# Four column tiles of 32 for TensorE's products in a first attention, and weight loads in pieces over it

## The chip, the cores and the metric

One Trainium2 chip, all eight cores, one program on each. Every core has its own 256 of the 2048 query rows and all 1601 context rows; the cores do not talk to each other. The metric is the device time of one execution in microseconds, that of the slowest core.

## The reference, cut to what matters

```python
x = x + tanh(g_xattn[0]) * L0_xattn(layernorm(x), ctx)   # 16 heads of 16, ALiBi bias, Wq, Wkv, Wo
x = x + tanh(g_ffn[0])   * L0_ffn(layernorm(x))          # both operands quantised to 6 bits, x @ W.T + b
x = x + tanh(g_xattn[1]) * L1_xattn(layernorm(x), ctx)   # 16 heads of 64, no bias
x = x + tanh(g_ffn[1])   * L1_ffn(layernorm(x))          # 8 experts, the best 2 of each token

# an attention: softmax(q @ k.T * scale + bias) @ v, heads side by side, @ Wo
# the bias of the first: -slope[head] * abs(key position - query position - (1601 - 2048))
```

`x` is 2048 x 256, `ctx` 1601 x 256, everything f32.

## The kernel before, in words

Five engines run one instruction list each, in order, and wait on semaphores that the lists set by hand; there is no planner. Keys are in 13 tiles of 128 (`KT`, the last with 65), a core's queries in two of 128 (`NT`). A product that needs f32 precision in f16 is made from two halves of each operand (`split_product`, three products for each 128 of depth).

*The helper `tiled`* cuts a product by output rows (the weights' columns): with `wide=P` it is one product of 128 columns of weights, with 64 or 32 it is two or four of that many, each with its own weights in its own columns of the array, each reading the same moving operand and writing its own 64 or 32 partitions of one bank. Its products are all on line 1147.

*First attention* (`attention(0)` on TensorE, ScalarE and VectorE): four iterations (`n`) of four heads, two heads to a pair `p`. An iteration has 26 units (`u`): 13 key tiles times two pairs. For each unit TensorE makes one `score` (keys by queries, 512 columns: two heads by 256 queries; key tiles 0 and 1, in which a key may stand on either side of a query, as blocks of 128 with added correction products with `IDP` and `XTAB`), ScalarE takes its exponent into `PB` (line 641), and after every second unit TensorE makes two `weigh` (line 1376: values by exponents, f32, 256 columns, each head in its own 32 columns of the array). `score` waits for the exponent two scores back (two banks), `weigh` comes two to three scores late. Between them TensorE makes for the next iteration the products of `chunk` (queries by 400 keys), of which VectorE takes the row maxima (line 879); there are 32 in an iteration, spread by hand over units 0 to 19, with four banks. Then `turn_maxima` turns the maxima into rows, which ScalarE writes into the queries (line 615). `denominators`, `output` and `queries0` of later pairs also go between the units, at fixed places; in the last iteration so do the keys of pair 0 of the second attention (`keys1`, at units 13, 16, 19, 22).

*Before it*: keys of the first attention (`keys0`), split into halves and stacked by transfers on SyncE's queue (`stack`), queries of pairs 0 and 1, then the 32 chunks of iteration 0 with values and queries of pairs 2 and 3 between them (list `BETWEEN`); TensorE waits for the first stacked keys before the first chunk.

*Between the attentions*: keys and values of pairs 0 to 2 of the second attention, the small feed-forward layer (`turn`, the bias products of line 1506, the products of line 1511), two layer norms (list `CHAIN`), then the first 16 chunks of the second attention with further keys, queries and values (list `AMONG`). The second attention has one pair to an iteration, and every product in it is 64 wide. Only there (`p >= AHEAD`, 3) are keys, values and queries made inside the attention.

*SyncE's queue* issues all large transfers in order. The second attention's weights `W1S` (keys' and values'), `WO0`, `FW`, `WQ1`, `WO1` stand behind all stacked keys. VectorE turns `W1S` to f16 (`w1_to_high`, iteration 0, units 22 to 25) and GpSimd makes the second half (lines 465 and 467), after the query remainders of its list.

Of the kernel before, what the change touches and what calls it, by code (L numbers as in the profile page):

```python
# [12 lines left out]
TC = T // CORES  # L13
P = 128
# [75 lines left out]
def program(nc, a, out):  # L90
# [5 lines left out]
    with es:  # L96
# [183 lines left out]
        BETWEEN = [("v", 0), ("v", 1), ("v", 2), ("v", 3), ("q", 2), ("v", 4), ("v", 5), ("v", 6), ("v", 7), ("v", 8),  # L280
# [3 lines left out]
        FW_SLOT, FWT_SLOT = 9, 24  # L284
        K1_SLOTS = {13: 0, 16: 1, 19: 2, 22: 3}
# [53 lines left out]
        def _(sp):  # L339
# [12 lines left out]
            load(BO[:, :], a["bo0"], bo_loaded)  # L352
            load(FFB_ROW[:, :], a["ffn_b"], ffb_loaded)
# [164 lines left out]
        def _(act):  # L518
# [188 lines left out]
            queries0_high(1)  # L707
            nc.scalar.activation(GATE[:, :], GRAW, ACT.Tanh).then_inc(gates, 1)
# [48 lines left out]
        def _(dve):  # L757
# [78 lines left out]
            def w1_to_high(v, k):  # L836
                dve.wait_ge(w1_loaded[v], 16)
# [128 lines left out]
            def attention(l):  # L966
                L = LS[l]
                for n in range(L.iters):
                    for u in range(L.units):
# [23 lines left out]
                        if l == 0 and n == 0 and u >= L.turn_at:  # L993
                            w1_to_high(*divmod(u - L.turn_at, KC))
# [144 lines left out]
        def _(pe):  # L1139
# [47 lines left out]
            def queries0(p):  # L1187
# [11 lines left out]
                for k in range(KC):  # L1199
                    last = tiled(P, o, WQ0[:, k, cols], YT[:, k, :], MAXROW, start=k == 0, stop=k == KC - 1)  # L1200
                last.then_inc(q0_mm, 1)

            def values0(t):
# [6 lines left out]
                if t >= 3:  # L1210
                    pe.wait_ge(v0_evac, t - 2)
                split_product(v0_bank(t)[:, 0:E], [lambda k, X_=X_: X_[:, k, t * P:t * P + P] for X_ in (CTH, CTL)],
                              [lambda k, W=W: W[:, 1, k, :] for W in (W0H, W0L)], rows=-(-kr // 32) * 32, wide=P).then_inc(v0_mm, 1)

            def keys1(p, c, third=None):
# [5 lines left out]
                                     only=None if third is None else range(2 * third, 2 * third + 2), wide=64 if p else P)  # L1221
# [3 lines left out]
            def values1(p, i, tiles=None):  # L1225
# [3 lines left out]
                for t in tiles or range(*VTILES[i]):  # L1229
# [3 lines left out]
                                         [lambda k, W=W: W[:, 1, k, cols] for W in (W1H, W1L)], wide=64)  # L1233
# [490 lines left out]
```

## Time and profile before

| | |
|---|---|
| median of 3 runs | 417.6 us (417.38 to 418.62) |
| the profiled execution | 417.3 us; span of the slowest core 415.3 |
| spans of the eight cores | 414.7, 415.0, 415.2, 413.8, 414.3, 415.3, 413.5, 414.6 us |
| mean granted clock of TensorE | 0.992, 0.991, 0.992, 0.996, 0.992, 0.992, 0.996, 0.996 |
| busy | TensorE 94%, its weight loads 67%, VectorE 76%, ScalarE 61%, GpSimd 40% |
| first chunks | 24.35 to 42.9 us |
| first attention, iterations 0 to 3 | 42.9 to 66.1, to 92.2, to 116.9, to 141.3 |
| between the attentions | 141.3 to 183.7 |
| second attention and experts | 183.7 to 412.6 |

Times in the rows below are us from the start of the span. PE is TensorE, PEld its weight loads, DVE VectorE, ACT ScalarE, POOL GpSimd. Products are pipelined: a record lasts longer than the product keeps the array, so records overlap, and the distance between starts tells the rate. A group of equal products stands in one row with its count. In the chain of waits each piece is followed back from the end of the run to what released it; "issue" is time in which an engine waited for nothing that the profile shows.

### The profile page before, as it was taken

What the parts mean: (1) busy time and instruction counts of PE and PEld (TensorE: products, weight loads), DVE (VectorE), ACT (ScalarE), POOL (GpSimd) and SP (SyncE); (2) the same over time, 40 slices, a digit from 0 to 9 for tenths busy, and PEclk for the clock granted to TensorE, in tenths of its full rate; (3) what the DMA queues carried; (4) which work ended last, traced back from release to release, by engine and by line L of the source; (5) the groups of instructions that cost most, each with busy time, mean ns of one, the idle gap of its engine ahead of it and who ended that gap; (6) DMA issues with size and microseconds to landing.
All of it is one profiled execution on the core that took longest, in us unless ns stands there. A gap on an engine that the chain in (4) does not pass through costs nothing.

```text
span 415.3 us, 11545 instructions; the slowest of 8 cores (413.5 to 415.3 us)
## 1 busy us (share of the span) xinstructions
PE 390.0 (94%) x4822; PEld 279.7 (67%) x4822; DVE 315.4 (76%) x607; ACT 254.0 (61%) x477; POOL 165.3 (40%) x162
## 2 busy tenths in 40 slices
PE   5989899999999999889999999999999988899997
PEld 5566544434433586556888888788888756588886
DVE  4889697949927586887988978789787989756443
ACT  2763767586597644767667767677675665315442
POOL 2331310059940400329765654657646694000000
PEclk9899999999999998999999999999999999999999
DMA  7949920000000100510311213122031420000000
GB/s 182 204 104 233 284 101 2 2 1 3 2 0 2 41 3 5 140 42 2 103 41 47 70 30 105 41 79 65 3 103 43 123 82 2 0 2 2 2 2 26
DMA packets 14629, 24.11 MB, mean 58 GB/s; under 512 B 1211, under 2 KB 9788, under 8 KB 14564
## 3 DMA queue, kind: packets, MB, share of 16 engines
q1 hardware_dynamic: 14161, 23.09, 20.5%
q8 instruction: 38, 0.62, 0.6%
q10 hardware_dynamic: 416, 0.28, 0.5%
q14 instruction: 14, 0.11, 0.1%
HBM read 17.37 MB, written 0.26 MB: 42 GB/s over the span
## 4 chain that ended last, share of the span: by engine, by line
PE 62%; DVE 26%; issue 4%; ACT 4%; DMA 3%; SPq 0%; POOL 0%; ACTq 0%; DVEq 0%; POOLq 0%
PE bank L1147 47%; PE bank L1376 12%; DVE MX L879 10%; DVE R L860 3%; DVE REC L902 3%; ACT PB L641 2%; DMA U<-ctx_t 2%; PE bank L1153 2%; DMA U<-W1H 1%; DVE U L951 1%; DVE WQ L951 1%; DVE ACC L936 1%; DVE ACC L964 1%; DVE W1H L951 1%; DVE U L860 1%
## 5 line engine op out<-in xcount | busy, mean ns | idle before, releaser
L879 DVE TENSOR_REDUCE MX<-bank 128x1 f32<-128x400 f32 (+1 forms) x256 | 132.8, 563 | 37.1 <-PE bank L1147 36.1
L641 ACT ACTIVATE PB<-bank 128x512 f32<-128x512 f32 (+1 forms) x208 | 120.9, 596 | 50.4 <-PE bank L1147 48.0
L513 POOL TENSOR_TENSOR ACC<-ACC,PB 128x512 f32<-128x512 f32 (+1 forms) x77 | 107.0, 1390 | 60.1 <-DVE ACC L936 31.9
L1147 PE MATMUL bank<-U 109*128 109x128 f16 (+4 forms) x328 | 65.0, 301 | 5.6 <-ACT PB L641 1.9
L1147 PEld LDWEIGHTS bank<-U 109*128 109x128 f16 x328 | 26.8, 97 | 38.9 <-ACT PB L641 20.5
L1376 PE MATMUL bank<-PB,U 128*32 128x256 f32 (+2 forms) x520 | 47.7, 389 | 0.1
L1376 PE MATMUL bank<-PB,R 128*64 128x256 f32 (+1 forms) x312 | 41.7, 380 | 0.0
L1147 PE MATMUL bank<-QA,R 128*64 128x256 f16 x312 | 39.7, 273 | 0.8 <-ACT PB L641 0.5
L1147 PE MATMUL bank<-QB,R 128*64 128x256 f16 x312 | 39.6, 272 | 0.0
L1147 PE MATMUL bank<-W1H,CTH 128*64 128x128 f16 x416 | 36.8, 219 | 0.0
L1147 PE MATMUL bank<-W1L,CTH 128*64 128x128 f16 x416 | 36.7, 219 | 0.0
L1147 PE MATMUL bank<-W1H,CTL 128*64 128x128 f16 x416 | 36.7, 219 | 0.0
L860 DVE SCALAR_TENSOR_TENSOR R<-bank,R 64x400 f16<-64x400 f32 (+1 forms) x48 | 27.6, 575 | 9.6 <-ACT R L575 8.4
L1147 PE MATMUL bank<-R,QA 128*64 128x401 f16 (+1 forms) x192 | 30.9, 338 | 2.5 <-DVE QA L871 1.1
L902 DVE RECIPROCAL REC<-bank 128x64 f32<-128x64 f32 x48 | 24.8, 537 | 10.3 <-PE bank L1147 9.1
L575 ACT ACTIVATE R<-bank 64x400 f16<-64x400 f32 (+1 forms) x48 | 24.0, 499 | 8.7 <-PE bank L1147 8.1
L754 ACT ACTIVATE PB<-bank 128x512 f32<-128x512 f32 (+1 forms) x32 | 17.0, 604 | 17.7 <-PE bank L1147 17.7
L1376 PEld LDWEIGHTS bank<-PB,U 128*32 128x32 f32 (+2 forms) x520 | 16.3, 113 | 16.8 <-issue 10.8
L1376 PEld LDWEIGHTS bank<-PB,R 128*64 128x64 f32 (+1 forms) x312 | 23.9, 137 | 5.4 <-ACT PB L641 0.3
L592 ACT ACTIVATE R<-bank 128x512 f32<-128x512 f32 (+1 forms) x24 | 12.1, 514 | 23.0 <-PE bank L1147 23.0
L1147 PEld LDWEIGHTS bank<-W1H,CTH 128*64 128x64 f16 x416 | 24.9, 110 | 1.0 <-issue 0.7
L1147 PEld LDWEIGHTS bank<-W1L,CTH 128*64 128x64 f16 x416 | 24.8, 110 | 0.8
(189 smaller groups left out, 765.1 us busy)
## 6 DMA issues: line engine op xcount, KB each, us to landing
S<-w SPq DMA_DIRECT2D x14, 512.0 KB, 5.6
R<-R SPq DMA_DIRECT2D x12, 200.1 KB, 3.3
U<-W1H SPq DMA_DIRECT2D x6, 200.1 KB, 4.2
U<-ctx_t SPq DMA_DIRECT2D x3, 400.0 KB, 9.6
R<-wk SPq DMA_DIRECT2D x1, 1024.0 KB, 8.7
R<-wv SPq DMA_DIRECT2D x1, 1024.0 KB, 11.1
WQ<-wq SPq DMA_DIRECT2D x1, 1024.0 KB, 14.3
WO<-wo SPq DMA_DIRECT2D x1, 1024.0 KB, 16.4
```

Source lines behind the costliest of these rows:

```text
L513: nc.gpsimd.tensor_tensor(out=ACC[0:kr, n % 2, :], in0=ACC[0:kr, n % 2, :], in1=PB[0:kr, s % PR, :], op=ALU.add).then_inc(p_added, 1)
L575: nc.scalar.activation(KAB[s][rows, 0, j, c0:c0 + w], bank[rows, 0:w], ACT.Copy, scale=1 / WSCALE).then_inc(kv_hi, 1)
L592: nc.scalar.activation(V1[p % RING][0:kr, t0:t1, :], bank[0:kr, 0:(t1 - t0) * P].rearrange("p (t c) -> p t c", c=P), ACT.Copy, scale=1 / W ...
L641: nc.scalar.activation(PB[0:kr, s % PR, :], SBANK[s % 2][0:kr, :], ACT.Exp, scale=L.scale).then_inc(exp_done[l], 1)
L754: nc.scalar.activation(to[:, half], BANK[i % 4][:, :], ACT.Gelu, scale=1 / WSCALE).then_inc(done, 1)
L860: nc.vector.scalar_tensor_tensor(out=KAB[s][rows, 1, j, c0:c0 + w], in0=bank[rows, 0:w], scalar=1 / WSCALE, in1=KAB[s][rows, 0, j, c0:c0 + ...
L879: nc.vector.tensor_reduce(MX[:, i, qt, ch:ch + 1], MBANK[l][c % len(MBANK[l])][:, 0:w], axis=AX.X, op=ALU.max).then_inc(mx_reduced[l], 1)
L902: nc.vector.reciprocal(REC[:, at], EBANK[:, at]).then_inc(rec_done[l], 1)
L951: nc.vector.scalar_tensor_tensor(out=EW[e][1][:, half], in0=estage[e][:, half], scalar=WSCALE, in1=EW[e][0][:, half], op0=ALU.mult, op1=AL ...
L1147: last = mm(o[at:to], lhs[:, at:to], rhs, **flags)
L1153: mm(bank[:, 0:P], IDF[:, :], IDF[:, :], start=True, stop=True)
L1376: last = mm(OBANK[rows, 0:TC], v, PB[0:kr, s % PR, TC * j:TC * j + TC], start=t == 0, stop=t == KT - 1)
```

## The change

The products of the first attention, and the queries and values ahead of it, are cut into tiles of 32 (the keys ahead of it, `keys0`, stay whole). Pairs 0 to 2 of the second attention, made before it begins, get whole products (pair 0's keys, made inside the first attention, tiles of 32). The queries of pair 2 move from the list `BETWEEN` to before the first chunk. The biases `BO` and `FFB_ROW` are loaded after the first stacked keys. The second attention's weights are loaded in ten pieces, each after a given number of scores, and `w1_to_high` moves from iteration 0 to iteration 1.

```diff
-        BETWEEN = [("v", 0), ("v", 1), ("v", 2), ("v", 3), ("q", 2), ("v", 4), ("v", 5), ("v", 6), ("v", 7), ("v", 8),
+        BETWEEN = [("v", 0), ("v", 1), ("v", 2), ("v", 3), ("v", 4), ("v", 5), ("v", 6), ("v", 7), ("v", 8),
...
+        SPREAD = 6
...
-            load(BO[:, :], a["bo0"], bo_loaded)
-            load(FFB_ROW[:, :], a["ffn_b"], ffb_loaded)
...
             stack(0, slice(half, C), stacked[0])
+            load(BO[:, :], a["bo0"], bo_loaded)
+            load(FFB_ROW[:, :], a["ffn_b"], ffb_loaded)
             for n in range(1, L0.iters):
                 stack(n, slice(0, C), stacked[n])
-            load(W1S[:, 0], a["wk1"].rearrange("(k p) n -> p k n", p=P), w1_loaded[0])
-            load(W1S[:, 1], a["wv1"].rearrange("(k p) n -> p k n", p=P), w1_loaded[1])
-            load(WO0[:, :, :], a["wo0"].rearrange("(n p) e -> p n e", p=P), wo_loaded[0])
-            load(FW[:, :, :], a["ffn_w"].rearrange("(i p) e -> p i e", p=P), fw_loaded)
-            load(WQ1[:, :, :], a["wq1"].rearrange("(k p) n -> p k n", p=P), wq1_loaded)
-            load(WO1[:, :, :], a["wo1"].rearrange("(n p) e -> p n e", p=P), wo_loaded[1])
+
+            kp = lambda name, k: a[name].rearrange("(k p) n -> p k n", p=P)[:, k]
+            pieces = [(W1S[:, v, k], kp(("wk1", "wv1")[v], k), w1_loaded[v]) for v in range(2) for k in range(KC)]
+            pieces[1:1] = [(WO0[:, :, :], a["wo0"].rearrange("(n p) e -> p n e", p=P), wo_loaded[0])]
+            pieces += [(FW[:, :, :], a["ffn_w"].rearrange("(i p) e -> p i e", p=P), fw_loaded)]
+            pieces += [(WQ1[:, k], kp("wq1", k), wq1_loaded) for k in range(KC)]
+            half = PAIRS // 2
+            pieces += [(WO1[:, half * i:half * i + half], a["wo1"].rearrange("(n p) e -> p n e", p=P)[:, half * i:half * i + half],
+                        wo_loaded[1]) for i in range(2)]
+            for i, piece in enumerate(pieces):
+                sp.wait_ge(scored[0], SPREAD * i + 1)
+                load(*piece)
...
             queries0_high(1)
+            for j in range(2):
+                queries0_full(2, j)
...
-                        if l == 0 and n == 0 and u >= L.turn_at:
+                        if l == 0 and n == 1 and u >= L.turn_at:
                             w1_to_high(*divmod(u - L.turn_at, KC))
...
-                    last = tiled(P, o, WQ0[:, k, cols], YT[:, k, :], MAXROW, start=k == 0, stop=k == KC - 1)
+                    last = tiled(32, o, WQ0[:, k, cols], YT[:, k, :], MAXROW, start=k == 0, stop=k == KC - 1)
...
-                              [lambda k, W=W: W[:, 1, k, :] for W in (W0H, W0L)], rows=-(-kr // 32) * 32, wide=P).then_inc(v0_mm, 1)
+                              [lambda k, W=W: W[:, 1, k, :] for W in (W0H, W0L)], rows=-(-kr // 32) * 32, wide=32).then_inc(v0_mm, 1)
...
-                                     only=None if third is None else range(2 * third, 2 * third + 2), wide=64 if p else P)
+                                     only=None if third is None else range(2 * third, 2 * third + 2), wide=64 if p >= AHEAD else P if p else 32)
...
-                                         [lambda k, W=W: W[:, 1, k, cols] for W in (W1H, W1L)], wide=64)
+                                         [lambda k, W=W: W[:, 1, k, cols] for W in (W1H, W1L)], wide=64 if p >= AHEAD else P,
+                                         rows=P if p >= AHEAD else kr)
...
-                    last = tiled(64, query_bank(p)[:, 0:TC], WQ1[:, k, p * P:p * P + P], YT[:, k, :], start=k == 0, stop=k == KC - 1)
+                    last = tiled(64 if p >= AHEAD else P, query_bank(p)[:, 0:TC], WQ1[:, k, p * P:p * P + P], YT[:, k, :], start=k == 0, stop=k == KC - 1)
...
-                        tiled(P, o[:, own], QP[0:TERMS, p, at], KP[0:TERMS, p, own], start=True, stop=False)
+                        tiled(32, o[:, own], QP[0:TERMS, p, at], KP[0:TERMS, p, own], start=True, stop=False)
...
-                    last = tiled(64, o[:, 0:w], QA[:, s, at], KAB[s][:, 0, j, c0:c0 + w], start=True, stop=True)
+                    last = tiled(64 if n else P, o[:, 0:w], QA[:, s, at], KAB[s][:, 0, j, c0:c0 + w], start=True, stop=True)
...
-                        last = tiled(P, o[:, :], KP[0:TERMS, p, kt], QP[0:TERMS, p, :], start=True, stop=True)
+                        last = tiled(32, o[:, :], KP[0:TERMS, p, kt], QP[0:TERMS, p, :], rows, start=True, stop=True)
...
             for s in K0_PARTS[2]:
                 keys0(s)
+            queries0(2)
```

In `chunk` and `score` the other products of the first attention change in the same way, from `P` to 32, and so do those of `turn_maxima`, `denominators` and `output`. The waits on `w1_loaded`, `wq1_loaded` and `wo_loaded[1]` count two pieces each in place of one.

## Rows read from the trace of the kernel before

**Rows 1.** The page, chain that ended last: share of the span by engine.
```profile
PE 62%; DVE 26%; issue 4%; ACT 4%; DMA 3%; SPq 0%; POOL 0%; ACTq 0%; DVEq 0%; POOLq 0%
```

**Rows 2.** The chain by line, in 42.8:66.1, 66.1:92.2, 92.2:117 and 116.9:139.7.
```profile
by line: PE bank L1147 62.4%; PE bank L1376 24.7%; ACT PB L641 4.8%; issue 4.5%; ACT ACC L534 2.4%; ACT U L615 1.3%; ACTq L632 0.1%
...
by line: PE bank L1147 49.4%; PE bank L1376 19.9%; DVE MX L879 9.6%; DVE REC L902 6.1%; ACT PB L641 4.7%; issue 4.4%; ACT ACC L534 2.2%; DVE OO L913 1.6%; DVE OO L909 1.3%; ACT U L615 1.1%; ACTq L632 0.1%
...
by line: PE bank L1147 43.3%; PE bank L1376 18.7%; DVE MX L879 14.1%; DVE REC L902 6.4%; ACT PB L641 4.8%; issue 4.6%; DVE OO L913 3.1%; DVE X L927 3.0%; DVE OO L909 1.4%; ACT U L615 1.2%; ACTq L632 0.1%
...
by line: PE bank L1147 45.1%; PE bank L1376 24.2%; ACT PB L641 13.5%; issue 11.2%; ACT R L575 5.4%; PE bank L1171 1.9%; ACTq L632 0.3%
```

**Rows 3.** Timeline of TensorE, first attention: start us, us, engine, line, operation.
```profile
61.45 0.64 PE L1376 MATMUL bank<-PB,U 128*32 128x256 f32 x8
62.02 0.60 PE L1147 MATMUL bank<-U 109*128 109x512 f16 x2
62.56 0.42 PE L1376 MATMUL bank<-PB,U 128*32 128x256 f32 x4
```

**Rows 4.** Timeline of TensorE, second attention.
```profile
184.85 0.34 PE L1147 MATMUL bank<-R,QA 128*64 128x400 f16 x2
185.02 1.03 PE L1376 MATMUL bank<-PB,R 128*64 128x256 f32 x8
185.88 0.28 PE L1147 MATMUL bank<-QA,R 128*64 128x256 f16 x2
```

**Rows 5.** Timeline of TensorE, second attention: value products of 128 columns, width 64.
```profile
215.63 0.25 PE L1147 MATMUL bank<-W1H,CTH 128*64 128x128 f16 x2
215.69 0.25 PE L1147 MATMUL bank<-W1L,CTH 128*64 128x128 f16 x2
```

**Rows 6.** Timeline of TensorE's weight loads, first attention.
```profile
61.45 0.16 PEld L1376 LDWEIGHTS bank<-PB,U 128*32 128x32 f32 x8 [0.23 <-ACT PB L641]
```

**Rows 7.** Busy time by stretch: its length, then PE, PEld, DVE, ACT, POOL.
```profile
57.10:62.50 5.40, 5.40 (x47) 2.03 (x45) 5.38 (x12) 3.43 (x7) 1.15 (x1) 1.00 0.00 0
...
77.10:83.60 6.50, 6.50 (x53) 3.36 (x54) 5.99 (x12) 3.03 (x6) 0.00 (x0) 1.00 0.01 3
...
102.50:113.90 11.40, 10.94 (x91) 4.38 (x89) 10.88 (x23) 6.32 (x12) 10.73 (x17) 1.00 0.01 1
...
128.30:139.70 11.40, 11.10 (x93) 4.09 (x92) 6.14 (x11) 9.86 (x20) 0.56 (x1) 1.00 0.00 0
```

**Rows 8.** Groups of TensorE's products in 42.9:141.3, forms together and apart.
```profile
L1147 PE MATMUL bank<-U 109*128 109x512 f16 (+4 forms) x284 | 56.4, 303 | 3.6 <-ACT PB L641 1.9 <-ACT U L615 0.8 <-DVE MX L879 0.3
L1376 PE MATMUL bank<-PB,U 128*32 128x256 f32 (+1 forms) x416 | 33.7, 391 | 0.1
...
L1147 PE MATMUL bank<-U 109*128 109x128 f16 x100 | 14.4, 220 | 2.9 <-ACT PB L641 1.9 <-ACT U L615 0.8
```

**Rows 9.** The first chunks: TensorE's timeline, the maxima, VectorE's timeline later.
```profile
24.35 0.22 PE L1147 MATMUL bank<-U 109*128 109x128 f16 x1 [1.63 <-DMA U<-W1H]
...
29.07 1.05 PE L1147 MATMUL bank<-YT,R 128*96 128x256 f32 x4
...
L879 DVE TENSOR_REDUCE MX<-bank x32: 562/566/575, 24.8 to 40.9; 128x1 f32<-128x400 f32 x24, 128x1 f32<-128x401 f32 x8
...
57.12 5.87 DVE L879 TENSOR_REDUCE MX<-bank 128x1 f32<-128x401 f32 x12
```

**Rows 10.** The chain's transfer of stacked keys, and its stretch (last column GB/s).
```profile
19.29 4.82 DMA U<-W1H
...
18.00:24.30 6.30, 4.72 (x26) 2.81 (x24) 4.18 (x7) 5.31 (x11) 3.97 (x3) 1.00 0.62 103
```

**Rows 11.** Timeline of GpSimd: the split's first step.
```profile
90.81 0.41 POOL L465 TENSOR_SCALAR R<-R 128x256 f32<-128x256 f32 x1
```

**Rows 12.** Between the attentions: a piece of the chain, and its stretch.
```profile
158.75 2.89 PE bank L1511 x8
...
158.80:161.70 2.90, 2.90 (x10) 2.16 (x12) 2.02 (x5) 1.00 (x2) 0.00 (x0) 0.68 0.00 0
```

More of the change, by code:

```diff
@@ L1292, in chunk @@
                         own = slice(P * qt, after)
-                        tiled(P, o[:, own], QP[0:TERMS, p, at], KP[0:TERMS, p, own], start=True, stop=False)
-                        tiled(P, o[:, own], XTAB[:, qt, j, :], IDP[:, p, :], start=False, stop=True)
+                        tiled(32, o[:, own], QP[0:TERMS, p, at], KP[0:TERMS, p, own], start=True, stop=False)
+                        tiled(32, o[:, own], XTAB[:, qt, j, :], IDP[:, p, :], start=False, stop=True)
                         if qt:
-                            tiled(P, o[:, 0:P * qt], QP[0:TERMS, p, at], KP[0:TERMS, p, 0:P * qt], start=True, stop=True)
-                    last = tiled(P, o[:, after:w], QP[0:TERMS, p, at], KP[0:TERMS, p, c0 + after:c0 + w], start=True, stop=True)
+                            tiled(32, o[:, 0:P * qt], QP[0:TERMS, p, at], KP[0:TERMS, p, 0:P * qt], start=True, stop=True)
+                    last = tiled(32, o[:, after:w], QP[0:TERMS, p, at], KP[0:TERMS, p, c0 + after:c0 + w], start=True, stop=True)
                 else:
@@ L1317, in turn_maxima @@
                         at = TC * j + P * i
-                        last = tiled((P, 64)[l], EBANK[:, at:at + P], MS[:, j, i, :], IDH[:, :], 64, start=True, stop=True)
+                        last = tiled((32, 64)[l], EBANK[:, at:at + P], MS[:, j, i, :], IDH[:, :], 64, start=True, stop=True)
                 last.then_inc(m_turned[l], 1)
@@ L1340, in score @@
                             own = block % NT == t
[L1341 removed]
+                            last = tiled(32, o[:, cols], KP[0:TERMS, p, kt], QP[0:TERMS, p, cols], start=True, stop=not own)
                             if own:
[L1343 removed]
+                                last = tiled(32, o[:, cols], IDP[:, p, :], XTAB[:, t, j, :], start=False, stop=j > 0)
                             if own and j == 0:
[L1345 removed]
+                                last = tiled(32, o[:, cols], IDP[:, p, :], XTAB[:, t, 2, :], start=False, stop=True)
                     else:
[L1347 removed]
+                        last = tiled(32, o[:, :], KP[0:TERMS, p, kt], QP[0:TERMS, p, :], rows, start=True, stop=True)
                 else:
@@ L1385, in denominators @@
                     pe.wait_ge(osb_done[l], n + 1)
-                    last = tiled(P, EBANK[:, 0:TC], SEL[:, :], OO[:, 0, :], start=True, stop=True)
+                    last = tiled(32, EBANK[:, 0:TC], SEL[:, :], OO[:, 0, :], start=True, stop=True)
                 else:
@@ L1405, in output @@
                     o = SBANK[i][:, 0:E] if last_iter else EBANK[:, E * i:E * i + E]
-                    last = tiled((P, 64)[l], o, OO[:, 1, P * i:P * i + P], (WO0, WO1)[l][:, n, :], start=True, stop=True)
+                    last = tiled((32, 64)[l], o, OO[:, 1, P * i:P * i + P], (WO0, WO1)[l][:, n, :], start=True, stop=True)
                     if i == NT - 1 or last_iter:
```

9 lines of the change are left out of this document (3 added, 6 removed).

## Prediction

> **What bounds the kernel now.** Five views, in this order. The chain of waits of the whole run [rows 1] comes first: TensorE holds most of it, VectorE a quarter, so the question is what TensorE does with its time. The same chain cut to the four iterations of the first attention [rows 2] shows two lines for TensorE: the products of the helper (line 1147) and `weigh` (line 1376), which alone is 24.7, 19.9, 18.7 and 24.2% of the four. In the timeline of TensorE [rows 3] one looks not at the durations but at the distance from one start to the next: `weigh` begins at 61.45, the next product at 62.02, so the group costs 0.57 us; two whole 512-column products follow, and the next `weigh` begins 0.54 later. The same view of the second attention [rows 4], where all products have one width (64), gives what such work costs without a change of width: 0.86 us for eight f32 products in two column tiles, so 0.215 for each pair, and 0.17 for a pair of 400 columns. Fourth comes the table of busy time by stretch [rows 7], for which engine is next in line where TensorE gets faster. Last are the views of VectorE, GpSimd and the transfers round the moved work [rows 9 to 11].
>
> **What a change of width costs.** A `weigh` group of the first attention is eight f32 products in four tiles of 32: two rounds of 0.215, 0.43 us. It takes 0.57 [rows 3], so 0.14 is lost after it. The two 512-column products ahead of the next group take 0.54 instead of 0.43 (0.215 each, by the same rate), so 0.11 is lost there too. At 185.02 f16 products of 64 go over into f32 ones of 64 and back with nothing lost on either side [rows 4]: it is the width and not the type. A group loses 0.24 us (0.14 plus 0.11, less 0.01 by which a product that waits starts late anyway).
>
> **The first attention.** Everything in it becomes tiles of 32, so these losses go. There are 52 groups (416 products, eight each [rows 8]). On the chain lie 10, 9, 8 and 9 of them, 36: the shares say so (24.7% of 23.3 us is 5.8, ten times 0.57; 19.9% of 26.1, 18.7% of 24.8 and 24.2% of 22.8 likewise) [rows 2]. 36 x 0.24 = 8.6 us would be the gain if nothing else came due. What comes due [rows 7]:
> 57.1 to 62.5, three groups on the chain: VectorE is busy with chunk maxima for 5.38 of 5.40 us. Nothing to gain, -0.7.
> 77.1 to 83.6, three groups: VectorE 5.99 of 6.50, so 0.5 is free of 0.7 and I take 0.4, -0.3.
> 102.5 to 113.9, four groups: VectorE 10.88 of 11.40, 0.5 free of 0.96, -0.5.
> 128.3 to 139.7, four groups: ScalarE 9.86 of 11.40, exponents and key copies in a fixed order; I take half of 0.96, -0.5.
> 6.6 us are left. Elsewhere the loop from exponent to score to exponent closes in behind TensorE; I take a quarter off the 22 groups there (5.3 us), -1.3. That leaves 5.3 us.
>
> **What the tiles cost.** A whole 128-wide product becomes four loads and four products. No row shows f16 in tiles of 32; the nearest are f16 in tiles of 64 and f32 in tiles of 32. In the first, two loads and two products of 128 columns follow each other every 0.055 us [rows 5], which is the rate of one whole product. In the second the eight loads of a group all lie in its first 0.16 us [rows 6], the last four while the first round of products streams. So I take streaming as unchanged and price only the ends. A group lasts 0.64 us from first start to last end [rows 3]; a product of this size 0.38 (1.03 less three rounds of 0.215 [rows 4]), and 0.215 + 0.38 = 0.60, so 0.04 is for four tiles that start one behind the other and for a load that shows where it could not go ahead. I take 0.03 over a whole product, each time the chain leaves TensorE for another engine, some 26 times in the first attention: 0.8 us. Bounds: 0, if these ends hide, and the load's part (about 0.027) for every product, which is the first rival. Net gain of the first attention: 4.5 us.
>
> The Trainium skill, page "TensorE: Matmul & The Clock Gate", Part 3, "The mechanism", says that a load overlaps a running product only where the row group differs, and column tiles share all their rows. By that rule the loads of each product would stand between products, as in the first rival. The trace does not agree: the pairs of 64, which share their rows too, keep 0.055 us [rows 5].
>
> **Third pair of queries, and biases later.** `queries0(2)` moves from among the first chunks to before them, where TensorE waits 1.63 us for the stacked keys [rows 9]; its four products take 4 x 0.215 = 0.86 and fit. ScalarE's two copies of it move with it, ahead of the first value copies, for which TensorE waits three products later: hidden; without that cover TensorE would wait about their length, a us. The 32 maxima of this stage start from 24.8 to 40.9, 16.1 us for 31 steps, where twelve elsewhere take 5.87 us, 0.48 a step (less the last one's 0.57): 31 x 0.48 = 14.9 [rows 9]. The 1.2 us of holes are what can be won; TensorE, 0.86 ahead, fills most. Moving `BO` (131 KB) off the queue ahead of the stacked keys, the last of which landed at 24.11, lets these land earlier, up to 1.3 us at the 103 GB/s of that stretch [rows 10]; VectorE is not free for the first maximum before 24.8, so it only helps TensorE to run ahead. Two new changes of width, around queries 0 and 1, cost 0.1. Sum: 0.9 us, bounds 0.3 and 1.2.
>
> **Loads in pieces.** One piece goes out for every six scores, the last at score 55, in the third iteration; all are waited for later (keys' and values' weights at unit 22 of the second iteration, `WO1` in the second attention). The stretch in which they are moved now shows no longer maxima or products than the next, so nothing is gained. `w1_to_high` moves an iteration on, again behind that iteration's last maxima on VectorE. GpSimd's split follows it; it began at 90.81 [rows 11], held back by the query remainders ahead of it, and the first piece will be ready about then. Price 0. If it came late, the cover is that pair 0's keys, which need the split, come 13 units into the fourth iteration (from 116.9): 26 us after 90.8 for it to end.
>
> **Whole products for pairs 0 to 2.** A 64-wide pair and a whole product take the same time. What goes are changes of width on the chain between the attentions, before and after line 1511 [rows 12] and behind the last turn, 4 x 0.1. New are two around the turn of the maxima before the second attention, 0.2. Net 0.2, bounds 0 and 0.6.
>
> **Sum.** 4.5 + 0.9 + 0.2 = 5.6, and 0.5 more for what the chain of the first attention shows as issue (4.4 to 11.2% [rows 2]), part of which follows a change of width: 6.1 us. The profiled execution took 417.3 us (span 415.3 and 2.0 around it), 0.3 below the median of the runs. 417.3 - 6.1 = 411.2 us.
>
> **Rivals.**
> *Loads or issue do not keep up with four tiles (slower).* Place: every product of the first attention and of the stage before it, some 560 (284 of the largest group [rows 8], the rest by the same list). At 0.027 us of shown load each that is 15 us, two thirds of it on the chain: 10 us, 421 us in all. The same would come if four instructions in 0.055 us [rows 5] were the most that issue: a product of 128 columns would take 0.11 instead of 0.057, some 170 of them in the attention (100 of one kind [rows 8]), 9 us, 420 us. It decides from 0.016 us a product on (6.1 over two thirds of 560). For it: no row of f16 in 32. Against it: rows 5 and 6.
> *The others take it all (no change).* Only the 0.9 of the first stage and some tenths remain, 416.5 us. For it: 5.38 of 5.40 [rows 7]. Against it: TensorE and issue hold 92% of the first iteration's chain [rows 2].
> *TensorE alone is the bound.* All 52 groups, 12.5 us, less 0.8, plus 1.1: 404.5 us. Against it: rows 7.
> *The clock.* From 158.8 to 161.7 TensorE's granted clock was 0.68 [rows 12], part of it at the lower level of 1.2 GHz, after a stretch with the one-row products of line 1506. Without the fall these 2.9 us of products would take 1 us less: 410.2 us. It changes no sign.
>
> **Chances.** Forecast (407 to 415.5) 0.72; TensorE alone (under 407) 0.06; no change 0.09; slower 0.11; the rest lies between. A measurement of this kernel tells 0.3% (1.25 us) from no change. Faster 0.80, same 0.09, slower 0.11. The range, 406.8 to 416.0, goes from the 8.6 + 1.2 + 0.6 of the upper bounds to where little but the first stage gains.
>
> **What would show it.** Right: `weigh` to next product 0.43 to 0.45 in the first attention, 512-column products 0.215 apart in four tiles; the iterations shorter by 1 to 1.7 us each, the third least; VectorE without holes from 25 to 41 us; GpSimd's split from about 89 us. Wrong: four-tile products further apart than 0.23, or iterations as long as before with VectorE or ScalarE in TensorE's place.

## The result, and the profile after

The changed kernel takes 413.89 us (median of 5 runs, 413.21 to 415.32) against 417.6 us: ratio 0.9911, interval 0.989 to 0.9932, so 0.9% or 3.7 us faster. 411.2 was forecast, 2.7 us less, inside the range given. The profiled execution took 413.28 us, its slowest core's span is 411.5.

The page's chain by engine answers to [rows 1]; below it are TensorE's busy line, whose last number counts the products, and the queue that carries the engines' instructions: packets, MB and share of the transfer engines.

```profile
PE 57%; DVE 29%; issue 6%; ACT 5%; DMA 2%; POOL 0%; SPq 0%; ACTq 0%; DVEq 0%; POOLq 0%
```

```profile
PE 382.5 (93%) x6180; PEld 285.6 (69%) x6180; DVE 316.8 (77%) x607; ACT 253.1 (62%) x477; POOL 166.3 (40%) x162
...
q8 instruction: 49, 0.80, 0.8%
```

Before, there were 4822 products and as many loads, and 38 packets on that queue: 2716 instructions and 11 packets of 16 KB more, some 247 instructions for each packet.

TensorE's timeline in the first attention, core 0 [rows 3]:

```profile
50.64 0.40 PE L1156 MATMUL bank<-U 109*32 109x512 f16 x4 [0.36 <-ACT PB L648]
50.86 0.61 PE L1386 MATMUL bank<-PB,U 128*32 128x256 f32 x8
51.30 1.07 PE L1156 MATMUL bank<-U 109*32 109x512 f16 x20
```

From the start of a 512-column product in four tiles to the `weigh` behind it are 0.22 us, from there to the next product 0.44, where it was 0.57: both changes of width are gone, and four tiles stream like one (0.22 us against 0.215).

The chain by line in the four iterations, 44.8:67.1, 67.1:92, 92:116.6 and 116.6:136.9 [rows 2], and the busy time of the same stretches [rows 7]:

```profile
by line: DVE MX L888 35.9%; PE bank L1156 32.4%; issue 12.1%; ACT PB L648 7.8%; ACT ACC L541 4.8%; PE bank L1386 3.9%; ACT U L622 2.8%; DVE MS L904 0.9%; ACTq L639 0.1%
...
by line: PE bank L1156 35.6%; ACT PB L648 15.3%; issue 14.4%; DVE MX L888 9.7%; PE bank L1386 9.2%; DVE REC L911 6.7%; ACT ACC L541 5.4%; ACT U L622 2.5%; DVE OO L922 1.7%; DVE OO L918 1.4%; ACTq L639 0.4%
...
by line: DVE MX L888 35.8%; PE bank L1156 24.2%; issue 11.5%; ACT PB L648 7.4%; DVE REC L911 6.8%; PE bank L1386 5.3%; DVE OO L922 3.2%; DVE X L936 3.0%; ACT U L622 2.6%; DVE OO L918 2.0%; DVE MS L904 0.8%; ACTq L639 0.1%
...
by line: PE bank L1156 40.1%; ACT PB L648 23.5%; PE bank L1386 15.4%; issue 14.6%; ACT R L582 6.0%; PE bank L1180 2.9%; ACTq L639 0.4%
```

```profile
44.80:67.10 22.30, 21.20 (x550) 12.91 (x538) 17.06 (x35) 17.65 (x32) 4.01 (x5) 1.00 0.36 112
67.10:92.00 24.90, 23.25 (x566) 13.39 (x566) 22.91 (x44) 17.91 (x35) 5.81 (x7) 1.00 0.27 84
92.00:116.60 24.60, 21.67 (x526) 11.79 (x526) 19.77 (x41) 16.51 (x30) 23.12 (x37) 1.00 0.08 25
116.60:136.90 20.30, 19.55 (x398) 9.87 (x398) 12.28 (x24) 17.86 (x35) 2.46 (x3) 1.00 0.01 2
```

`weigh` has shrunk from a fifth or a quarter of each chain to 4 to 15%; VectorE's maxima are first in the first and third iterations, ScalarE's exponents come up in the second and fourth. TensorE is no longer busy throughout.

VectorE in the first chunks [rows 9], and GpSimd's split [rows 11]:

```profile
26.29 4.90 DVE L888 TENSOR_REDUCE MX<-bank 128x1 f32<-128x401 f32 x10
31.38 4.12 DVE L888 TENSOR_REDUCE MX<-bank 128x1 f32<-128x401 f32 x8 [0.19 <-PE bank L1156]
35.76 6.94 DVE L888 TENSOR_REDUCE MX<-bank 128x1 f32<-128x400 f32 x14 [0.27 <-PE bank L1156]
...
89.97 0.73 POOL L472 TENSOR_SCALAR R<-R 128x256 f32<-128x256 f32 x1
```

The ten maxima of the first row follow each other every 0.48 us, the eight of the next every 0.51, the last fourteen every 0.49, with a hole before each of the two later rows. From the first start to the last it is 15.8 us, where it was 16.1 and 14.9 was hoped for.

What is new are stalls of TensorE in the middle of a group, with nothing to wait for. Core 0, third iteration, timeline and then waits (total, times, longest):

```profile
93.31 0.29 PE L1156 MATMUL bank<-U 109*32 109x128 f16 x8
93.43 0.29 PE L1156 MATMUL bank<-XTAB,IDP 128*32 128x128 f16 x8
...
93.77 0.23 PE L1156 MATMUL bank<-IDP,XTAB 128*32 128x128 f16 x2
94.46 0.23 PE L1156 MATMUL bank<-IDP,XTAB 128*32 128x128 f16 x2 [0.46 <-issue]
...
PE bank L1156 <- issue: 1.0, 2, 0.6
```

Two of the four tiles of one product start at 93.77, the other two 0.69 later. Every core has one to four such stalls in the first attention, at the same few products, a start 0.3 to 1.3 us after the last.

Where the time went is best read from stages, cut at the starts of VectorE's first maximum and of ScalarE's exponents; medians over the eight cores of one profiled execution, in us. The iterations repeat to some hundredths where no stall falls into them, so small differences show here that the whole time cannot tell. The start of the program (to the first maximum, 23.5 to 26.7 us on single cores before the tiles of 64 below) scatters most and is left out; from the second attention's first exponent to its last all kernels agree within 0.2 us by their medians. The profiled execution of queries_biases_alone fell in a slower state on two cores, which shows in the stretches behind its fourth iteration alone and which the medians leave out. The first column scatters too: whole_alone and pieces_alone do that stage as the kernel before does, and stand at 18.23 and 18.68 to its 18.69, with 18.18 on the fastest core of each.

| kernel | first chunks | it. 0 | it. 1 | it. 2 | it. 3 | to second attention | after last exponent |
|---|---|---|---|---|---|---|---|
| before | 18.69 | 23.67 | 26.13 | 24.70 | 21.51 | 40.72 | 56.16 |
| changed | 18.32 | 22.30 | 25.04 | 24.33 | 20.29 | 40.45 | 56.53 |
| tiles_alone | 19.14 | 27.89 | 24.94 | 23.76 | 20.29 | 40.67 | 56.16 |
| queries_biases_alone | 17.91 | 23.67 | 26.13 | 24.70 | 21.51 | 40.72 | 56.16 |
| pieces_alone | 18.68 | 23.67 | 26.13 | 24.88 | 21.51 | 40.72 | 56.53 |
| whole_alone | 18.23 | 23.67 | 26.14 | 24.70 | 21.52 | 40.26 | 56.16 |
| tiles_loads_late | 19.22 | 22.29 | 28.61 | 24.02 | 20.29 | 40.66 | 56.16 |
| slots | 18.32 | 22.29 | 25.16 | 24.03 | 20.29 | 40.45 | 56.53 |
| sixtyfour | 21.43 | 26.34 | 28.55 | 24.38 | 22.13 | 40.98 | 56.53 |
| chunk_stage_whole | 17.95 | 22.85 | 24.99 | 24.01 | 20.29 | 40.45 | 56.53 |
| stage_whole_2 | 18.39 | 22.29 | 24.56 | 24.66 | 20.50 | 40.96 | 56.53 |
| nine_pieces | 18.37 | 22.29 | 24.56 | 25.49 | 20.51 | 40.45 | 56.42 |
| before_half_maxima | 18.60 | 23.66 | 25.73 | 23.83 | 21.51 | 40.73 | 56.17 |
| after_half_maxima | 18.27 | 21.70 | 24.20 | 22.52 | 20.29 | 40.45 | 56.53 |

The four iterations together went from 96.0 to 92.0 us. The first chunks won 0.4, the stretch between the attentions 0.3, and the end lost 0.4.

### The profile page after: what moved, and what is told of

Same layout as the page of the kernel before. It is cut to its first block, busy times and chain, and to the rows that moved or that the text cites. A ratio compares the mean times of both kernels' runs of the same rounds, so it can differ in the third digit from the quotient of the medians.

```text
span 411.5 us, 14265 instructions; the slowest of 8 cores (408.8 to 411.5 us)
## 1 busy us (share of the span) xinstructions
PE 382.5 (93%) x6180; PEld 285.6 (69%) x6180; DVE 316.8 (77%) x607; ACT 253.1 (62%) x477; POOL 166.3 (40%) x162
## 4 chain that ended last, share of the span: by engine, by line
PE 57%; DVE 29%; issue 6%; ACT 5%; DMA 2%; POOL 0%; SPq 0%; ACTq 0%; DVEq 0%; POOLq 0%
PE bank L1156 46%; DVE MX L888 12%; PE bank L1386 8%; DVE R L869 3%; DVE REC L911 3%; ACT PB L648 3%; DMA U<-ctx_t 2%; PE bank L1162 2%; DVE U L960 1%; DVE WQ L960 1%; DVE ACC L945 1%; DVE ACC L973 1%; DVE W1H L960 1%; DVE U L869 1%; PE bank L1180 1%
## 5 line engine op out<-in xcount | busy, mean ns | idle before, releaser
L1156 PE MATMUL bank<-U 109*32 109x128 f16 (+4 forms) x1304 | 74.7, 300 | 6.9 <-ACT PB L648 2.7
L1156 PEld LDWEIGHTS bank<-U 109*32 109x32 f16 x1304 | 34.9, 96 | 36.0 <-ACT PB L648 17.8
L1386 PE MATMUL bank<-PB,U 128*32 128x256 f32 (+2 forms) x520 | 49.3, 380 | 0.2 <-ACT PB L648 0.2
L1156 PE MATMUL bank<-W1H,CTH 128*64 128x128 f16 (+2 forms) x338 | 36.7, 219 | 0.0
L1156 PE MATMUL bank<-W1L,CTH 128*64 128x128 f16 (+2 forms) x338 | 36.7, 219 | 0.0
L1156 PE MATMUL bank<-W1H,CTL 128*64 128x128 f16 (+2 forms) x338 | 36.7, 219 | 0.0
L1156 PE MATMUL bank<-R,QA 128*64 128x400 f16 (+3 forms) x176 | 30.6, 337 | 2.5 <-DVE QA L880 1.0
L1386 PEld LDWEIGHTS bank<-PB,U 128*32 128x32 f32 (+2 forms) x520 | 22.2, 115 | 6.4 <-ACT PB L648 1.1
L1156 PEld LDWEIGHTS bank<-W1H,CTH 128*64 128x64 f16 (+2 forms) x338 | 23.9, 107 | 1.2 <-issue 0.8
L1156 PEld LDWEIGHTS bank<-W1L,CTH 128*64 128x64 f16 (+2 forms) x338 | 23.7, 107 | 0.9
```

The lines of the kernel that those rows point to most:

```text
L1156: last = mm(o[at:to], lhs[:, at:to], rhs, **flags)
L1386: last = mm(OBANK[rows, 0:TC], v, PB[0:kr, s % PR, TC * j:TC * j + TC], start=t == 0, stop=t == KT - 1)
```

## The experiments

### The four parts, each alone

**Tiles of 32 alone.**

```diff
-                        last = tiled(P, o[:, :], KP[0:TERMS, p, kt], QP[0:TERMS, p, :], start=True, stop=True)
+                        last = tiled(32, o[:, :], KP[0:TERMS, p, kt], QP[0:TERMS, p, :], start=True, stop=True)
...
```

> The kernel before with tiles of 32 in the first attention and the chunk stage alone; loads, order and pairs 0 to 2 stay. Theory (the width of the tiles carries the gain, and the loss against the forecast comes from VectorE and from TensorE waiting for its own instructions, of which it now has four times as many): the four iterations, 96.0 us before and 92.0 with the whole change, take 91.7 to 92.6, with stalls of 0.3 to 1.3 us inside groups of TensorE near the first scores of an iteration; ratio 0.989 to 0.992. Rival 1 (those stalls come from the loads in pieces, which run at the same time as the fetches of TensorE's instructions): 90.5 to 91.3 us, no such stall, ratio 0.986 to 0.988. Rival 2 (the gain comes from the moved loads, the width is worth nothing): 96 us, ratio 1.0.

Slower than before: ratio 1.0073 (1.0048 to 1.0098). No theory had that. The last three iterations are as in the changed kernel or better; the first takes 27.9 us (27.2 to 31.0). Core 2, waits of its first iteration, and busy time by stretch (the last three columns: granted clock, share of the transfer engines, GB/s):

```profile
PE bank L1376 <- issue: 5.0, 1, 5.0
...
PE bank L1147 <- issue: 1.9, 1, 1.9
```

```profile
44.00:47.30 3.30, 1.44 (x76) 0.99 (x64) 1.54 (x3) 1.38 (x3) 0.70 (x1) 1.00 0.98 283
47.30:50.80 3.50, 3.50 (x127) 3.15 (x127) 2.51 (x5) 1.65 (x4) 0.00 (x0) 1.00 0.98 265
50.80:56.20 5.40, 0.41 (x8) 0.00 (x0) 1.41 (x3) 1.48 (x3) 1.88 (x2) 0.73 0.98 322
56.20:60.00 3.80, 3.78 (x40) 1.94 (x44) 0.57 (x1) 1.39 (x3) 0.00 (x0) 0.50 0.16 53
60.00:66.00 6.00, 6.00 (x151) 4.41 (x147) 5.49 (x11) 4.66 (x9) 0.73 (x2) 0.99 0.01 3
```

TensorE resumes at 47.3, makes 127 loads and 127 products in 3.5 us and stands for 5.4, while the transfer engines are busy for 98% of the time. Those 254 instructions are about what one packet of the instruction queue carries (247 by the counts above). The queues from 46.5 to 53.7, and from 53.7 to 56.2 (packets, MB, share):

```profile
q1 hardware_dynamic: 1211, 1.98, 96.5%
...
q1 hardware_dynamic: 745, 0.83, 94.0%
q8 instruction: 1, 0.02, 2.3%
```

For 7.2 us the loads filled the transfer engines and no packet of instructions came; the next one, from 53.8 to 54.7, lies in the stretch in which TensorE still stands, until 56.2. The Trainium skill, page "Runtime: NRT & Kernel Launch", section "Instruction fetch mechanics", says that an engine's instructions come in blocks of 16 KiB, 256 instructions, that the next is fetched while the current one runs, and that this is mostly hidden. The trace agrees on the size; hidden it is in the kernel before, which uses one such packet in 13 to 15 us in the first attention, but not here, where one lasts 3.5 us.

**The queries and biases alone.**

```diff
+            queries0(2)
...
+            load(BO[:, :], a["bo0"], bo_loaded)      # now behind stack(0, ...)
```

> The kernel before with the third pair of queries earlier and the biases later, alone. Theory (TensorE, not a hole of VectorE, sets the pace of the chunk stage; what is moved only gives it a lead): first maximum to first exponent 18.7 us before becomes 18.3, nothing else moves, ratio 0.999. As predicted: 17.8 us, ratio 0.998. Rival (TensorE's lead is lost at the values): 18.7, ratio 1.0.

17.91 us, ratio 0.9972 (0.9958 to 0.9987): 0.8 us by medians, nearly the 0.9 predicted, but 0.3 against the kernel before's fastest core (18.18); by the scatter of this column the gain lies between the two. The ratio is below what the theory of this run gave; what took the rest in the changed kernel are the tiles, with which the stage went up to 19.14 when they came alone.

**The loads in pieces alone.**

```diff
+            for i, piece in enumerate(pieces):
+                sp.wait_ge(scored[0], SPREAD * i + 1)
+                load(*piece)
```

> The kernel before with the loads in pieces alone. Theory: the four iterations stay at 96.0 us within 0.3; the stretch after the last exponent goes from 56.16 to 56.5 us, because the program of the queue that stores the output is longer and its last instructions come later; ratio 1.000 to 1.001. Rival 1 (loads no longer next to the first iteration give VectorE and TensorE a tenth each): 95 us, ratio 0.998. Rival 2 (the pieces come too late for a wait): an iteration or the stretch between the attentions over 0.5 us longer, ratio 1.002 or more.

Ratio 1.0002 (0.9987 to 1.0016): nothing, with 0.37 us at the end, as foretold, and 0.2 in the third iteration, within what was allowed. Those 0.2 rather belong to the later `w1_to_high` than to the pieces: tiles_alone, which leaves it in iteration 0, has 23.76 in the third iteration, and tiles_loads_late, which moves it but has no large load there, 24.02; one of its copies, 1.16 us on VectorE, falls into that iteration. So a part that is worth nothing by itself is what turns tiles alone (1.0073) into the change (0.9911). The four parts' ratios multiply to 1.0073 x 0.9972 x 1.0002 x 0.9988 = 1.0035; the change is 1.2% below that, 5 us, in what the parts do to each other; the first iteration, 27.89 with the tiles alone and 22.30 with all parts, holds it.

**Whole products for pairs 0 to 2 alone.**

```diff
-                    last = tiled(64, query_bank(p)[:, 0:TC], WQ1[:, k, p * P:p * P + P], YT[:, k, :], start=k == 0, stop=k == KC - 1)
+                    last = tiled(64 if p >= AHEAD else P, query_bank(p)[:, 0:TC], WQ1[:, k, p * P:p * P + P], YT[:, k, :], start=k == 0, stop=k == KC - 1)
...
```

> The kernel before with whole products for pairs 0 to 2 alone. Theory: the stretch between the attentions, 40.72 us, becomes 40.4 to 40.5, all else stays, the stretch after the last exponent 56.16 too; ratio 0.999. As predicted: 40.5. Rival (the 0.37 us more at the end comes from this edit): 56.5 after the last exponent, ratio 1.0.

40.26 us, 0.46 less; ratio 0.9988 (0.997 to 1.0005). The end stays at 56.16, so the 0.37 there belong to the pieces.

### What starves TensorE

**The loads whole, but later.**

```diff
+            sp.wait_ge(scored[0], 27)
             load(WO0[:, :, :], a["wo0"].rearrange("(n p) e -> p n e", p=P), wo_loaded[0])
             load(W1S[:, 0], a["wk1"].rearrange("(k p) n -> p k n", p=P), w1_loaded[0])
...
```

> Tiles of 32 alone, with the six loads left whole but sent together only after the 27th score, at the start of the second iteration (the weights' halving on VectorE an iteration later, as in the change). Tiles of 32 with the loads where they were gave 27.9, 24.9, 23.8 and 20.3 us for the four iterations, with stalls of 2 to 5 us of TensorE in the first. Theory (fetches of TensorE's instructions queue behind whatever transfers were issued ahead of them): the stalls go with the loads into the second iteration: 22.2 to 22.9, then 27 to 31, 23.8, 20.3. Rival (the first iteration is the one that cannot do without the spread, for the stacked keys or something else in it, and the loads do no harm elsewhere): first 27 to 28 as before or, if they were the stacked keys, second 24.7 to 25.3; the sum 91 to 92 us in the latter case.

The stalls went with the loads: 22.29 and then 28.61 (27.2 to 31.6). No ratio came of it, as only two executions can be compared: 420.4 and 421.0 us, against 416.8 to 418.4 of the kernel before. Core 3, by stretch, and the longest waits of TensorE:

```profile
44.00:66.00 22.00, 20.96 (x558) 13.03 (x550) 16.88 (x34) 17.24 (x32) 4.42 (x5) 1.00 0.01 3
...
71.00:75.00 4.00, 1.68 (x40) 1.18 (x43) 0.37 (x1) 0.76 (x2) 0.00 (x0) 1.00 0.92 263
...
80.00:85.00 5.00, 3.36 (x37) 2.79 (x38) 1.58 (x4) 0.60 (x1) 0.00 (x0) 0.67 0.96 338
```

```profile
PE bank L1377 <- issue: 3.1, 1, 3.1
PE bank L1148 <- issue: 1.6, 1, 1.6
```

The first iteration, with the transfer engines idle, has no stall; where they are busy for 92 and 96%, TensorE stands (not always: from 75 to 80 us they are busy for 94%, and it works for 4.39 of 5.00). It is neither the first iteration nor the stacked keys.

**The pieces away from the short products.**

```diff
-                sp.wait_ge(scored[0], SPREAD * i + 1)
+                sp.wait_ge(scored[0], AWAY[i])        # 9, 13, 17, 21, 35, 39, 43, 47, 61, 65
```

> The changed kernel with its ten pieces sent at other scores: none in the first eight scores of an iteration, where short products use up TensorE's instructions fastest (scores 9, 13, 17, 21, 35, 39, 43, 47, 61 and 65 instead of 1, 7, 13 to 55). Theory (the stalls of 0.3 to 1.3 us left in the changed kernel are fetches that meet a piece): the iterations, 22.30, 25.04, 24.33 and 20.29 us, become 22.3, 24.7 to 24.8, 23.8 and 20.3, so 0.7 us less; ratio to before 0.989 to 0.990. Rival (they are the rate of TensorE's instructions alone): as the changed kernel within 0.2 us, ratio 0.991.

22.29, 25.16, 24.03, 20.29: the first and third iterations lost their stalls on all cores, the second kept one on most (0.85 us from start to start on core 0, at a `weigh` as in the changed kernel). Together 0.2 us, ratio 0.9911 (0.9878 to 0.9945): between theory and rival. For the stall that is left the rival holds. Core 0, by stretch, and the `weigh` that stalls:

```profile
66.00:67.20 1.20, 1.12 (x44) 0.87 (x48) 1.09 (x3) 1.00 (x3) 0.00 (x0) 1.00 0.00 0
67.20:68.50 1.30, 1.30 (x88) 1.17 (x80) 1.11 (x3) 1.06 (x3) 0.00 (x0) 1.00 0.06 13
...
68.82 0.61 PE L1386 MATMUL bank<-PB,U 128*32 128x256 f32 x7
69.90 0.38 PE L1386 MATMUL bank<-PB,U 128*32 128x256 f32 x1 [0.47 <-issue]
```

From 66 to 70 us the transfer engines move one packet of instructions and nothing else. It begins at 67.2 and has come at 68.5; TensorE, which takes 168 instructions in those 1.3 us, goes on at 69.9. At that rate the 250 of a packet last some 1.9 us (an estimate), less than the 2.7 from the packet's start to the next product. So short products can outrun the fetch with no load in the way. On all seven cores with this stall nothing else had moved for over 2 us when the packet began.

**A larger piece.**

```diff
-            pieces += [(WO1[:, half * i:half * i + half], a["wo1"].rearrange("(n p) e -> p n e", p=P)[:, half * i:half * i + half],
-                        wo_loaded[1]) for i in range(2)]
+            pieces += [(WO1[:, :, :], a["wo1"].rearrange("(n p) e -> p n e", p=P), wo_loaded[1])]
```

> As stage_whole_2, with the last weights of the second attention in one piece instead of two, so the program of the queue is two instructions shorter. Theory (the 0.37 us at the end is where the last instructions of that program come to lie): the stretch after the last exponent becomes 56.16 us, or stays at 56.53 if two instructions are too few; the third iteration, which has that load, 24.0 to 24.6. Rival (it is the pieces as transfers): 56.4 in between.

Its base is stage_whole_2 below. Ratio 0.9937 (0.992 to 0.9954) against that one's 0.9875, for one piece of 1024 KB instead of two of 512: more than was expected. Core 5, the issue of the load, and TensorE some microseconds later:

```profile
WO<-wo SPq DMA_DIRECT2D x1, 1024.0 KB, 6.4
```

```profile
92.47 0.28 PE L1154 MATMUL bank<-U 109*32 109x128 f16 x6
94.45 0.23 PE L1154 MATMUL bank<-U 109*32 109x128 f16 x2 [1.71 <-issue]
```

The stall at this place, 0.55 to 1.05 us from start to start on the seven cores of stage_whole_2 that have it, became 1.4 to 2.7 us on all eight; the median of the third iteration is 0.8 longer. The medians of the times are 2.2 us apart (414.62 and 412.4); where the rest lies, one profiled execution does not show. The end came to 56.42. In the records of SyncE the idle 0.3 us moved from before its last but one instruction to behind it, with one record fewer ahead (77 in place of 78), while no piece is moved in the last 300 us. That speaks for a place in the program, as the theory had it; but 56.42 is the figure of the rival, and the cause of these 0.3 us stays open.

### The width itself

**Tiles of 64 beside `weigh` of 32.**

```diff
-                        last = tiled(32, o[:, :], KP[0:TERMS, p, kt], QP[0:TERMS, p, :], rows, start=True, stop=True)
+                        last = tiled(64, o[:, :], KP[0:TERMS, p, kt], QP[0:TERMS, p, :], rows, start=True, stop=True)
...
```

> The changed kernel with tiles of 64 where it has 32; the weighing products stay at 32, so the width changes on either side of each of their groups as before, and TensorE has half as many instructions more. Theory (equal widths are what gains): the four iterations take 95.5 to 96.5 us against 96.0 before and 92.0 with the change, ratio 0.998 to 1.002. Rival (narrow tiles gain by themselves, by loads that run ahead): 92 to 93 us, ratio 0.990 to 0.993.

Ratio 1.0282 (1.0253 to 1.0311), beyond both. Core 5, the queries of one pair:

```profile
61.46 2.27 PE L1156 MATMUL bank<-YT,R 128*64 128x256 f32 x8
63.66 0.63 PE L1156 MATMUL bank<-U 109*64 109x512 f16 x6
```

A pair's queries have 96 columns, which are cut into 64 and 32 here: 2.2 us from start to start for what takes 0.86 at one width. That is 1.3 us more for each of eight pairs, three of them before the first maximum, one in the first chunks, two each in the first two iterations. Without these the iterations are 23.7, 25.9, 24.4 and 22.1, some 96 us: as before the change, which is what the theory said, though it had missed the cut of the 96 columns. By this sum narrow tiles gain nothing and equal ones do. The first chunks are 3.1 us longer, of which one pair explains 1.3; the rest is open.

**Whole products in the first chunks.**

```diff
-                    last = tiled(32, o[:, after:w], QP[0:TERMS, p, at], KP[0:TERMS, p, c0 + after:c0 + w], start=True, stop=True)
+                    last = tiled(32 if n else P, o[:, after:w], QP[0:TERMS, p, at], KP[0:TERMS, p, c0 + after:c0 + w], start=True, stop=True)
...
```

> The changed kernel with whole products (128 wide) in the stage of the first chunk maxima, where nothing is weighed: queries, values, chunk products and the first turn of the maxima. Theory (tiles of 32 cost this stage 0.4 us in instructions and give it nothing): first maximum to first exponent 18.32 us becomes 17.9 as with the queries moved alone, the first iteration 22.3 with fewer stalls; ratio to before 0.989 to 0.991. Rival (no cost in the tiles, VectorE sets the pace): 18.3, ratio 0.991.

17.95, as with the queries alone; ratio 0.988 (0.9856 to 0.9904). No stall over 0.35 us is left in any iteration. The first iteration came to 22.85, since the queries of pairs 4 and 5, made inside it, were whole too; those of pairs 6 and 7 lie in the second. Core 5:

```profile
44.53 1.10 PE L1156 MATMUL bank<-YT,R 128*96 128x256 f32 x4
45.56 0.30 PE L1156 MATMUL bank<-U 109*32 109x128 f16 x8
```

1.03 us for products of 0.86.

**The same, with those queries in tiles of 32 again.**

```diff
-                    last = tiled(P, o, WQ0[:, k, cols], YT[:, k, :], MAXROW, start=k == 0, stop=k == KC - 1)
+                    last = tiled(P if p < 4 else 32, o, WQ0[:, k, cols], YT[:, k, :], MAXROW, start=k == 0, stop=k == KC - 1)
```

> As chunk_stage_whole, but the queries that are multiplied inside the first attention (pairs 4 to 7) in tiles of 32 again: there they had been whole, twice 0.28 us in the first iteration behind weighing products. Theory (a whole product between tiles of 32 costs 0.28 us, two changes of width): first iteration 22.85 becomes 22.3, first maximum to first exponent stays at 17.95, the others 25.0, 24.0 and 20.3; ratio to before 0.987. Rival (the 0.55 are fetches of instructions that fall elsewhere): 22.85 or another place, ratio 0.988.

The first iteration came back to 22.29: 0.28 us for a change of width there and back, against 0.24 in the forecast. The second went from 24.99 to 24.56, which the theory had overlooked. The time is 412.4 us, ratio 0.9875 (0.9858 to 0.9892), the best of all, 0.4% below the change by the ratios, whose intervals just meet. But the program of TensorE is now another length, a stall of 0.55 to 1.05 us is back in the third iteration on seven cores, and the first chunks take 17.9 to 18.5.

### What VectorE takes

```diff
-                nc.vector.tensor_reduce(MX[:, i, qt, ch:ch + 1], MBANK[l][c % len(MBANK[l])][:, 0:w], axis=AX.X,
+                nc.vector.tensor_reduce(MX[:, i, qt, ch:ch + 1], MBANK[l][c % len(MBANK[l])][:, 0:w if l or not n else w // 2], axis=AX.X,
```

> The kernel before, with the chunk maxima inside the first attention read over the first half of each chunk alone (200 of 400 columns), so VectorE has half that work; the output is not the reference's. Theory (VectorE hardly limits the kernel before): the iterations, 23.67, 26.13, 24.70 and 21.51 us, become 23.2, 25.3, 24.1 and 21.5, some 94 us instead of 96.

> The changed kernel, with the chunk maxima inside the first attention read over the first half of each chunk alone, as in the kernel before of the same call. Theory (VectorE takes some 2 to 3 us of what the width is worth, as the forecast had it): the iterations, 22.30, 25.04, 24.33 and 20.29 us, become 21.3, 23.3, 22.8 and 20.3, some 87.7 us; 6.3 us less than its counterpart, where the difference was 4.0. Rival (VectorE takes nothing, the fetches and ScalarE take the rest): the difference stays at 4.0 to 4.5 us.

The iterations take 94.7 us before and 88.7 after. With lighter maxima the change is worth 6.0 us in them, 4.05 with the real ones: VectorE takes 2.0 us, the low end of what the second theory gave. With each iteration at its least over the cores, to leave out stalls, the change is worth 7.2 and 4.7, so VectorE takes 2.5. In the kernel before it took 1.3 already (96.0 to 94.7), where 2 were expected. The fourth iteration, without maxima, stays as it was in both.

## Why the prediction came out as it did

**What a change of width costs**: right. 0.57 became 0.44, and the 0.54 of two products became 0.22 for one; the price of 0.24 us stood at 0.28 where whole queries were put back, and tiles of 64, which keep the changes of width, gained nothing.

**The first attention, 5.0 us with the "issue" holes**: 4.05 measured. With each iteration at its least over the cores of the changed kernel (22.28, 24.70, 24.01, 20.29), which is without a stall or with the smallest, it is 4.7. The deductions for VectorE (1.5 us named, and part of 1.3) match the 2.0 to 2.5 of the halved maxima. What was mis-sized is "issue": 0.5 us were to be won there, but its share of the chains rose from between 4 and 11% to between 12 and 15%, mostly in pieces of 0.4 to 0.6 us where the chain now runs through ScalarE, and stalls of TensorE for its instructions came in, about 0.7 us by the difference of those two numbers.

**What the tiles cost, 0.8 us at the ends**: not tested apart. That streaming stays was right (two products of 128 columns in 0.12 us, at 93.31); the 0.027 us of a load, the upper bound, which no row of the forecast shows, does not appear there. The rule of the Trainium skill (page "TensorE: Matmul & The Clock Gate", Part 3, "The mechanism") that a load overlaps a running product only where the row group differs does not agree with that for four tiles either, with eight loads in those 0.12 us.

**Third pair of queries, and biases later, 0.9 us**: 0.78 alone by medians (0.3 by the fastest cores), 0.37 in the change. Of the 1.2 us of holes some 0.3 were won. Alone the gain is inside the bounds; in tiles of 32 the stage has four times the instructions, takes 0.45 us more when the tiles come alone (18.66 on its fastest core against 18.18), and has nothing to gain, as nothing is weighed in it; the forecast had no term for that.

**Loads in pieces, 0**: the step that failed. Alone it is 0. Together with the tiles it is the difference between 1.0073 and 0.9911 less what the other parts give (0.4%), some 5 us. The forecast asked whether the loads slow down products or maxima, and the trace of before says no; it did not ask what else travels on the same transfer engines, though the page counts the packets of instructions. That the time came inside the range is in part luck: the edit happened to hold the split that the forecast put at nothing, and tiles with the loads left as they were take 419.9 to 422.2 us, outside it. The later `w1_to_high`, also put at 0, costs some 0.2 in the third iteration.

**Whole products for pairs 0 to 2, 0.2 us**: 0.27, and 0.46 alone; both are inside the bounds, and why it is 0.2 less in the change no run says.

**The end**: 0.37 us lost with the pieces, not foreseen; what speaks for a place in the program of SyncE's queue is told above.

**The rivals.** The first, that loads or issue do not keep up, gave 420 to 421 us; tiles without the pieces take about that, but by another way than the rival's: products of four tiles are hardly further apart (0.22 us against 0.215), and what TensorE lacks is the supply of instructions. VectorE as the next bound was in the sum. The clock's fall between the attentions is absent from all cores of the changed kernel and was on two of eight before (42.04 against 40.72), but it is on four of stage_whole_2 (41.5): it comes and goes, and is no part of the change. It costs 1.3 us by these numbers, where the forecast said 1. Two sums of the forecast slipped by 0.1 or a little more, with no effect: 417.3 less 0.9 is 416.4 before any tenths (416.5 was written), and less the upper bounds of 10.4 it is 406.9 (406.8).

**What would have shown it**: the spacing, and the split at 90 us instead of 89, came as said; three iterations are shorter by 1.1 to 1.4 us, the third by 0.4, least as said but under the bound of 1; VectorE's holes did not close.

That the stalls are waits for instruction packets is inferred, as no record names what TensorE waits for. The stalls follow the loads when these are moved, grow with the size of a piece, and have no semaphore; and in the five kernels above that stall most (tiles_alone, tiles_loads_late, slots, stage_whole_2, nine_pieces) and in the changed one TensorE goes on 1.2 to 1.6 us after such a packet has come, with one exception (0.8), whether the stall was 0.4 or 5.4 us long. So two things add up. One is the rate: slots shows a stall with no load near. The other is the loads: in the long waits of tiles_alone the packet comes late (none from 46.5 to 53.7 us), and once it comes it takes 0.9 us. Whether it is asked for late or waits behind other transfers is open, and so is why a given product stalls in one kernel and not in the next: the places move with the program's length and with the pieces, and no run separated the two.

## What to carry to other kernels

Count the instructions that an edit adds to an engine and the packets that bring them, and see whether large transfers fill the transfer engines in that stretch; a split of transfers that is worth nothing alone can be what makes the edit pay. Keep one width of tiles wherever products of different kinds take turns, also in remainders (96 columns cut into 64 and 32), and leave whole products where nothing narrower runs between them. Try the parts of a change alone and together before one of them is dropped as useless.

## What the runs showed of the hardware

TensorE used up one packet of instructions in 3.5 us and starved while transfers held 98% of the transfer engines: 5.0 us in one wait (tiles_alone, core 2). Its granted clock was 0.73 over that stall and 0.50, the lower of its two levels (1.2 GHz), from 56.2 to 60.0 us, although it had work again all that time. So a stall can cost more than its length: the iteration took 31.0 us in place of 22.3, 8.7 more, for waits of 5.0 and 1.9. With the transfer engines idle, a packet of instructions still took 1.0 to 1.4 us, and TensorE went on 2.4 to 2.7 us after the packet's start (slots, second iteration). A transfer of 1024 KB in place of two of 512 KB took a stall from between 0.55 and 1.05 us to between 1.4 and 2.7.
